# Finding a one-number flag on TensorE and VectorE instead of GpSimd, and keeping the softmax's per-head maxima and sums in PSUM

## The diff under test

The maximum of `furthest` over the 128 partitions, and the comparison that gives the flag, go from GpSimd to a TensorE transposition into PSUM, placed before the last three blocks of the table, and a VectorE reduction and comparison before the end of its list work. In the loop of layer 2 the tiles `head_max` and `head_sum` (128 x 8) become columns of the PSUM bank `ps_tr`, the bank that also holds the `iota` that L1218 reads; the two blocks after the loop keep theirs in SBUF.

```diff
-                   head_max[:, :], head_sum[:, :], ps_x, ps_x, 0)
+                   ps_tr[:, 0:heads], ps_tr[:, heads:2 * heads], ps_x, ps_x, 0)
...
-        last_main = main._replace(ps_tr=ps_sum[1], x_t_slot=1)
+        last_main = main._replace(head_max=head_max[:, :], head_sum=head_sum[:, :], ps_tr=ps_sum[1], x_t_slot=1)
...
+        s_far_turned = sem("s_far_turned")
...
             gather_free(3, stored)
-            pool.wait_ge(s_furthest, 1)
-            step(pool.tensor_reduce(worst[:, :], furthest[:, 0:1], AX_C, ALU.max))
-            step(pool.tensor_scalar(flag[:, :], worst[:, :], (P - 1) / 2, None, ALU.is_gt))
-            pool.sem_inc(s_flag, 1)
             gather_first(range(QUAD), stored, (1,))
...
+            def set_flag():
+                dve.wait_ge(s_far_turned, 1)
+                step(vec.tensor_reduce(worst[:, :], ps_x[0:1, P:2 * P], AX_X, ALU.max))
+                vec.tensor_scalar(flag[:, :], worst[:, :], (P - 1) / 2, None, ALU.is_gt).then_inc(s_flag, 1)
...
-                      wrap_first_iteration)
+                      set_flag, wrap_first_iteration)
...
             with pe.Fori(1, tab_blocks // 2 - 1) as i:
                 for s in range(2):
                     table1_block(i * 2 + s, s)
+            pe.wait_ge(s_furthest, 1)
+            transpose_into(ps_x[0:1, P:2 * P], furthest[:, 0:1]).then_inc(s_far_turned, 1)
             for n in range(tab_blocks - 3, tab_blocks):
                 table1_block(n, n % 2)
```

More of the change, by code:

```diff
@@ L27 @@
 I32 = mybir.dt.int32
-AX_C = mybir.AxisListType.C
 AX_X = mybir.AxisListType.X
```

## The program it belongs to

```python
def rgcn_layer(x, W, b, src, dst, edge_type):
    xt = einsum('ni,rio->rno', x, W)                 # 8 rows of 256 per node
    return segment_sum(relu(xt[edge_type, src] + b), dst, num_segments=6250)

x = x + rgcn_layer(rgcn_layer(layernorm(x), W0, b0, ...), W1, b1, ...)

def ffn(x):                                          # heads = 8, head size 64
    slice_weights = softmax((x_mid @ W_slice + b_slice) / temp, axis=-1)   # per node and head
    slice_token = einsum('bhnc,bhng->bhgc', fx_mid, slice_weights) / (slice_weights.sum(2) + 1e-5)
    # 64 x 64 attention among the slice tokens of each head, then back to the nodes:
    return (out_slice spread over the nodes by slice_weights) @ W_out + b_out

return x + ffn(layernorm(x))
```

## Where the time went without the edit

| what | value |
|---|---|
| median of 3 runs (lowest, highest) | 4137.17 us (4133.21, 4140.7) |
| the profiled execution: its own time, its span | 4127.03 us, 4125.2 us |
| busy over the span: PE / DVE / ACT / POOL | 72% / 34% / 12% / 71% |
| chain that ended last: POOL L668 / issue / PE / DMA / DVE | 49% / 21% / 20% / 6% / 3% |
| stage from 2250 to 3900 us (layer 2): POOL busy / PE busy | 1252.06 us / 1078.16 us of 1650 |

### One profiled run, no edit

One profiled execution on the slowest core, in us unless ns is written; L12 is line 12 of the kernel. 1 busy time (PEld: TensorE's weight loads), 2 busy tenths in 40 slices (PEclk: granted clock), 3 DMA queues, 4 the chain that ended last, 5 costly groups with the idle time before them and its releaser, 6 DMA issues.

```text
span 4125.2 us, 60947 instructions
## 1 busy us (share of the span) xinstructions
PE 2976.0 (72%) x9534; PEld 1976.5 (48%) x9534; DVE 1399.8 (34%) x2790; ACT 508.2 (12%) x942; POOL 2926.4 (71%) x3079
## 2 busy tenths in 40 slices
PE   8998878777767767767766666666666666666669
PEld 3444655555544444444444444444444444444447
DVE  7886322322222222222223333333333333333332
ACT  3442100101000000000011111111111111111110
POOL 0677777777777777777777777777777777777740
PEclk9999999999888888889888777888888888788889
DMA  7887445665444444444443343443433333434326
GB/s 219 300 320 257 130 149 180 195 188 185 147 139 139 130 139 139 130 140 132 133 128 112 116 116 113 115 115 113 116 115 113 115 114 115 115 114 116 115 85 179
DMA packets 274458, 601.58 MB, mean 146 GB/s; under 512 B 85673, under 2 KB 150161, under 8 KB 261778
## 3 DMA queue, kind: packets, MB, share of 16 engines
q0 software_dynamic: 146688, 400.75, 33.6%
q1 hardware_dynamic: 111374, 186.51, 13.1%
q10 hardware_dynamic: 16004, 11.01, 0.9%
HBM read 459.99 MB, written 138.01 MB: 145 GB/s over the span
## 4 chain that ended last, share of the span: by engine, by line
POOL 49%; issue 21%; PE 20%; DMA 6%; DVE 3%; POOLq 0%; DVEq 0%; ACT 0%; SPq 0%
POOL messages L668 49%; PE ps_q L1525 9%; PE ps_sum L1614 7%; DMA messages<-table,rows_now 6%; PE ps_q L1813 2%; DVE h_block L1294 1%; DVE rows_now L1217 1%; PE ps_q L1659 0%; PE ps_tr L1511 0%; DMA table<-table_out 0%; DVE table_out L1055 0%; DVE h_block L1300 0%; DVE carry L1302 0%; POOLq L365 0%; DVEq L1217 0%
## 5 line engine op out<-in xcount | busy, mean ns | idle before, releaser
L668 POOL DMA_INDIRECT messages<-table,rows_now x2784 | 2664.3, 957 | 854.3 <-issue 823.8
L1614 PE MATMUL ps_sum<-messages,onehot 128*128 128x256 f32 x5984 | 1826.9, 461 | 980.2 <-DMA messages<-table,rows_now 953.9
L1614 PEld LDWEIGHTS ps_sum<-messages,onehot 128*128 128x128 f32 x5984 | 1316.1, 229 | 1470.0 <-DMA messages<-table,rows_now 1098.3
L1525 PE MATMUL ps_q<-w_rel,x_t 128*128 128x512 f32 x1568 | 697.4, 598 | 0.6 <-ACT x_t L827 0.6
L1294 DVE TENSOR_TENSOR h_block<-ps_sum,carry 128x256 f32<-128x256 f32 x98 | 41.6, 425 | 1263.0 <-PE ps_sum L1614 1215.4
L1525 PEld LDWEIGHTS ps_q<-w_rel,x_t 128*128 128x128 f32 x1568 | 298.6, 193 | 338.1 <-issue 331.9
L1218 DVE TENSOR_TENSOR onehot<-ps_tr,edge_col 128x2048 f32<-128x2048 f32 x196 | 449.1, 2291 | 0.0
L1055 DVE TENSOR_TENSOR table_out<-ps_q,bias 128x512 f32<-128x512 f32 x392 | 267.9, 690 | 451.6 <-PE ps_q L1525 437.2
L842 ACT ACTIVATE table_out<-table_out 128x512 f32<-128x512 f32 x392 | 238.9, 626 | 751.0 <-DVE table_out L1055 414.9
L1300 DVE TENSOR_TENSOR h_block<-h_block,ps_sum 64x256 f32<-64x256 f32 x98 | 41.6, 425 | 653.3 <-PE ps_sum L1614 653.3
L668 POOL DMA_INDIRECT messages<-table,edge_row x208 | 198.1, 953 | 70.6 <-issue 61.3
(11 more groups left out here) (198 smaller groups left out, 1230.6 us busy)
## 6 DMA issues: line engine op xcount, KB each, us to landing
table<-table_out SPq DMA_DIRECT2D x96, 1024.0 KB, 4.7
carried<-table SPq DMA_DIRECT2D x4480, 1.0 KB
carried<-table ACTq DMA_DIRECT2D x4480, 1.0 KB
messages<-table,rows_now POOLq DMA_INDIRECT x2784
spilled_messages<-messages SPq DMA_DIRECT2D x24, 640.0 KB, 6.2
messages<-spilled_messages SPq DMA_DIRECT2D x120, 128.0 KB, 3.0
w_rel<-slice_weights_t SPq DMA_DIRECT2D x50, 256.0 KB, 3.7
slice_weights_t<-weights_t SPq DMA_DIRECT2D x49, 256.0 KB, 2.4
```

The source lines that it names most:

```text
L668: pool.indirect_dma_start(out=target, out_offset=None, in_=table, in_offset=bass.IndirectOffsetOnAxis(ap=rows, axis=0)).then_inc(semaphore ...
L1525: last = mm(ps_q[c][:, :], x_t[:, slot, k * P:(k + 1) * P], w_rel[:, k, c * bank:(c + 1) * bank], start=(k == 0), stop=(k == 1))
L1614: last = mm(ps_sum[h][:, 0:dim], onehot[:, h, t, :], source, start=(t == 0), stop=(t == tiles[-1]))
```

## Timing with the edit

New time over old: 0.9933, so faster.

| | before | after |
|---|---|---|
| median of 4 runs | 4138.93 us (4133.21 to 4140.74) | 4110.53 us (4108.96 to 4111.59) |
| ratio | | 0.9933, 95% interval 0.9916 to 0.9951 |
| span of the profiled execution | 4125.2 us | 4108.2 us |

The kernel became 28.4 us faster, more than twice the 12.5 us that were forecast.

The account below looks back on a forecast made before the run. The prediction took GpSimd's gathers to bound layer 2, where the softmax runs. It summed 11.7 us from the softmax's PSUM operands and 0.8 us from the first stage to 12.5 us, giving 4125 us, between 4117 and 4134.

Parts of the forecast that it names:

- What bounds the run: Layer 2: GpSimd's gathers follow each other 0.30 us apart, so any gather that takes longer lengthens the run.
- The softmax's tiles in PSUM: Layer 2's subtraction and multiplication get a PSUM operand, so gathers beside them are no longer held up; 11.7 us over 48 blocks.
- eleven blocks: Layer 2 blocks inspected: six gathers beside the subtraction or multiplication were 0.40 to 0.50 us too long, 2.74 us together.
- VectorE's own operations: Layer 2: they should take as long as before; small additions cost nothing, as VectorE waits some 10 us per half.
- The first stage: GpSimd loses two small flag operations, saving about 1.1 us; the transposition adds about 0.3 us to TensorE; net about 0.8 us.
- the danger for layer 2: GpSimd's regained time is lost again in layer norm's SBUF operations or waits for lists and slots; some 4 us left, 4133 us.
- The step that failed: First stage: 1.41 us from the start of GpSimd's reduction to the next gather, of which about 1.1 us is saved.
- 31 gathers of 1.25 us: Layer 2: one iteration's gathers at 0.95 + 0.30 us, put at 38.9 us, about the period of the blocks.
- 2.74 us over eleven blocks: Layer 2: total excess of six overlong gathers, put at 0.24 us per block and about 11.7 us over 48 blocks.

## Afterwards

### Why the forecast had the direction right and less than half of the size

The main cause of the measured gain is that one GpSimd instruction is gone from between the gathers: the comparison of one element (0.22 us) that set the flag at 330 us. In the kernel before, the median gather goes from 946 to 953 ns behind it and stays there, for 2884 gathers. With the flag's part of the change alone the kernel was 19.4 us faster (ratio 0.9951, 0.9935 to 0.9968). With the whole change and nothing added but a one-element comparison on GpSimd at the old place, it took 4123.79 us; with that comparison at the start, 4103.47 us on the same chip: 20.3 us for the place of one instruction, where 2884 x 7 ns are 20.2. The whole change with the maximum over partitions put back at the old place, and no comparison, showed no step and took 0.9935 of the time before. The rest of the gain, 7.7 us measured alone, is the softmax's.

- **What bounds the run: right.** The forecast said that GpSimd's gathers follow each other with 0.30 us between and that a gather that takes longer lengthens the run. The 20.2 us worked out from durations alone came back in the time (20.3 us).
- **The softmax's tiles in PSUM, 11.7 us: right in mechanism, somewhat large.** VectorE's subtraction and multiplication had both operands in SBUF, and gathers that started within them took up to 0.51 us longer. With one operand in PSUM the excess of overlong gathers from 2150 to 3950 us fell from 12.0 to 2.4 us, 9.6 us less; this part alone made the kernel 7.7 us faster (0.9978, 0.9969 to 0.9988, which is 5 to 13 us). The forecast went by eleven blocks, in which the two operations together cost 0.25 us per block. Over 46 blocks they cost 9.1 us, 0.20 per block, and 7.5 us in the kernel with the flag's part alone, so the cost changes with where the gathers happen to start. The Trainium skill, GPSIMD Engine Reference, section "Key points", says that GpSimd shares its SBUF interfaces with VectorE and contends with VectorE instructions that have two SBUF inputs. The trace agrees: after the change the addition of the bias, two SBUF inputs, still made a gather take 1.18 us. Not all of the rest is of that kind: the layer norm's scaling, with one large operand and two columns in SBUF, held up four gathers, by 77 ns at most.
- **VectorE's own operations: right.** The two took 687 and 686 ns with an operand in PSUM, against 695 and 694 without. The two reductions and the reciprocal that now write to PSUM took 695, 695 and 217 ns against 686, 686 and 203, so that VectorE spends 16 ns more per block.
- **The first stage, 0.8 us net: wrong in detail.** GpSimd did come 1.19 us earlier to the gather that waits for VectorE's layer norm, but that gather started at 352.43 us after the change where it had started at 352.34. The direct gain is zero. The forecast had named a wait that takes the time back as the danger for layer 2; it struck here.
- **The step that failed** was pricing the flag's work on GpSimd by its own length: "from the start of the reduction to the next gather went 1.41 us, of which about 1.1 us is saved". Its price was not in that gap but on every later gather, 7 ns each and 20 us in all. That this part paid at all is luck: it paid by a path that the forecast did not have. The trace of the kernel before showed the step, though not its cause: the view of the gathers' durations had 942 ns as the minimum and 946 as the median before 330 us, 949 and 953 after. The forecast took 0.95 us as the base throughout, which is rounded too coarsely to see a step of 7 ns, and put all of the 961 ns above 950 down to overlong gathers, though the median was 953.
- **Two slips in its sums** change nothing: 31 gathers of 1.25 us are 38.75 us and not 38.9, and 2.74 us over eleven blocks are 0.25 us each and 12.0 us in all, not 0.24 and 11.7.

What the profiled executions alone would have said is misleading: their spans differ by only 17.0 us. Ahead of 330 us, where the two kernels do the same gathers, these took 945.6 ns on the mean in the profiled execution of the kernel before and 947.9 in that of the kernel after; 2.3 ns over 3056 gathers are about 7 us. With a second profile of the kernel before, in which they took 948.3 ns (span 4135.7 us), the difference is 27.5 us.

Open: why the comparison does this, when the maximum over partitions at the same place does not, and when such a comparison ahead of the first gather does not. Which property of it matters (the operation, its single partition, its integer output) was not separated. Whether an operation between (the six memsets that follow the early comparison, for one) would undo it was not tried.

### What to carry to other kernels

Where thousands of like instructions on one engine bound a kernel, compare their minimum and median in nanoseconds, stretch by stretch: a step of 7 ns was 0.5% of this kernel, and the two-digit timeline hid it. Price a small instruction between them by what the later ones do, not by its own length alone; it may cost nothing at the start and 20 us in the middle. And where GpSimd's gathers set the pace, give VectorE's two-input operations an operand in PSUM if one is at hand: it cost VectorE 16 ns per block here.

### What the runs showed of the hardware

- One GpSimd `tensor_scalar` on one element, between indirect DMAs, was followed by indirect DMAs 7 ns longer each (946 to 953 ns) until the last, in each of the kernels that had it at that place; a maximum over 128 partitions there was not (949 and 949), nor was a `tensor_scalar` before the first indirect DMA (946 and 946).
- The same kernel's indirect DMAs were longer throughout in one execution than in another (medians 949 and 957 ns against 946 and 953; means about 2.6 ns apart), about 8 us over the run.
- A VectorE operation of 0.69 us with two SBUF inputs made a GpSimd indirect DMA up to 0.51 us longer if that started between 0.05 and 0.54 us into it: all 46 of them in the kernel before and in the one with the flag's part alone, and each ended as if it had started at 0.56 us. Those that started earlier or later took the usual 0.95 us. With one input in PSUM none of 41 that started between 0.05 and 0.55 us into the operation was longer.
